# Inverse wavelet transform by pairs of images, six of them inside the attention loop, and a repeated product of constants on TensorE ahead of this loop

## The edit

The inverse transform of the finest level is cut into four pairs of images. Pair 0 is rebuilt in the first block, pair 1 by VectorE during the first projection, pairs 2 and 3 in the first two rounds of the attention loop, each followed by its statistics. GpSimd's parts of the inverse transform go to VectorE, as do its two small subtractions for bias and class rows; the bias product for the second attention (`emb`, `hot`) goes from the second block to the end of the first. TensorE repeats a product of constants (`keep_busy`: 128 x 384, float32r) six times at the end of the first block and nine times at the head of the second, and the bias products of a projection no longer wait for its rows. The images are now loaded into the space of `w1` and `w2`, and `lohi` lies in `xrow`.

```diff
+        lohi = xrow[:, :, :].rearrange("p t d -> p (t d)").rearrange("p (b h r w) -> p b h r w", h=2, r=2, w=P)
+        a1 = sb("a1", [P, B, P], scope=attn0)
+        dlow = sb("dlow", [P, B, P], scope=attn0)
...
-        img = xrow[:, :, :].rearrange("p (b r) w -> p b r w", r=2)
-        lohi = sb("lohi", [P, B, 2, 2, P], scope=tok)
+        img = [a[:, :, :].rearrange("p i j -> p (i j)").rearrange("p (b r w) -> p b r w", r=2, w=2 * P) for a in (w1, w2)]
+        d1 = [dlow] + [sb(f"d1_{k}", [P, B, P], scope=tok) for k in range(1, 3)]
...
+        STATS = ((0, TPB), (TPB, 2 * TPB), (2 * TPB, 4 * TPB), (4 * TPB, 6 * TPB), (6 * TPB, NT))
+
+        def rebuild(dve, i):
+
+            q = slice(2 * i, 2 * i + 2)
+            nc.vector.tensor_tensor(d1[0][:, q, :], d1[0][:, q, :], rep(f1[:, 0, q, 0], 2, P), ALU.mult).then_inc(t["scaled"], 1)
+            dve.wait_ge(t["un2_done"], 1 if i == 0 else 3)
+            nc.vector.tensor_tensor(a1[:, q, 0::2], lh2[:, 0, q, :], lh2[:, 1, q, :], ALU.add).then_inc(t["a1_new"], 1)
+            nc.vector.tensor_tensor(a1[:, q, 1::2], lh2[:, 0, q, :], lh2[:, 1, q, :], ALU.subtract).then_inc(t["a1_new"], 1)
+            dve.wait_ge(t["scaled"], 3 + i)
+            dve.wait_ge(t["a1_new"], 2 * i + 2)
+            nc.vector.tensor_tensor(lohi[:, q, 0, 0, :], a1[:, q, :], d1[0][:, q, :], ALU.add).then_inc(t["low_half"], 1)
+            nc.vector.tensor_tensor(lohi[:, q, 0, 1, :], a1[:, q, :], d1[0][:, q, :], ALU.subtract).then_inc(t["low_half"], 1)
+            dve.wait_ge(t["low_half"], 2 * i + 2)
+            dve.wait_ge(t["d_mid"], 2 if i == 0 else 4)
+            to = hrow[:, :, :].rearrange("p (b r) d -> p b r d", r=2)
+            for odd in range(2):
+                nc.vector.tensor_tensor(to[:, q, :, odd::2], lohi[:, q, 0, :, :], lohi[:, q, 1, :, :], ALU.subtract if odd else ALU.add).then_inc(t["merged"], 1)
+
+        def keep_busy(to, times):
+
+            for _ in range(times):
+                nc.tensor.matmul(to[:, 0:3 * P], ones_r, counters[:, :, :].rearrange("p i n -> p (i n)"), start=True, stop=True)
...
+        def statistics0(dve, i):
+
+            t0, t1 = STATS[i]
+            dve.wait_ge(t["merged"], 2 * -(-t1 // (2 * TPB)))
+            for at in range(t0, t1):
+                nc.vector.bn_stats(stat0[:, at, :], hrow[:, at, :]).then_inc(n0["stat"], 1)
+            for at in range(t0, t1):
+                dve.wait_ge(n0["stat"], at + 1)
+                nc.vector.bn_aggr(mv0[:, at, :], stat0[:, at, :]).then_inc(n0["aggr"], 1)
...
-                pool.wait_ge(s["w_done"], 7)
-                nc.gpsimd.tensor_tensor(d1[:, :, 0, :], d1[:, :, 0, :], rep(f1[:, 0, :, 0], 2, P), ALU.mult).then_inc(s["scaled"], 1)
-                low_part(nc.gpsimd, braw[0:1, :], brow[0:1, :], blow[:, :]).then_inc(c["low"], 1)
-                pool.wait_ge(c["kv_high"], 2)
-                for i, a in enumerate((kc, vc)):
-                    low_part(nc.gpsimd, kvc[:, D * i:D * i + D], a[0:1, :], kvlow[:, i, :]).then_inc(c["kv_low"], 1)
-                pool.wait_ge(s["a1_new"], 6)
-                merge(nc.gpsimd, 1, 1)
+                deviations0(pool, 0)
...
+                dve.wait_ge(c["high"], 1)
+                low_part(nc.vector, braw[0:1, :], brow[0:1, :], blow[:, :]).then_inc(c["row_low"], 1)
+                dve.wait_ge(bias["emb_in"], 16 * 3)
+                nc.vector.tensor_scalar(emb[0:BUCKETS, :], emb[0:BUCKETS, :], 64.0, None, ALU.mult).then_inc(bias["emb"], 1)
...
-                    nc.vector.tensor_tensor(d1[:, :, k, :], d1[:, :, k, :], rep(f1[:, 0, :, k], 2, P), ALU.mult).then_inc(s["scaled"], 1)
+                    nc.vector.tensor_tensor(d1[k][:, :, :], d1[k][:, :, :], rep(f1[:, 0, :, k], 2, P), ALU.mult).then_inc(s["scaled"], 1)
...
-
+                dve.wait_ge(s["scaled"], 2)
+
+                def high_half(q):
+                    nc.vector.tensor_tensor(lohi[:, q, 1, 0, :], d1[1][:, q, :], d1[2][:, q, :], ALU.add).then_inc(s["d_mid"], 1)
+                    nc.vector.tensor_tensor(lohi[:, q, 1, 1, :], d1[1][:, q, :], d1[2][:, q, :], ALU.subtract).then_inc(s["d_mid"], 1)
+
+                high_half(slice(0, 2))
+                dve.wait_ge(c["kvc_ps"], 1)
+                nc.vector.tensor_tensor(kvc[:, :], bank[5][0:1, :], braw[0:1, D:3 * D], ALU.add).then_inc(c["kvc"], 1)
+                rebuild(dve, 0)
+                statistics0(dve, 0)
+                dve.wait_ge(c["kv_high"], 2)
+                for i, a in enumerate((kc, vc)):
+                    low_part(nc.vector, kvc[:, D * i:D * i + D], a[0:1, :], kvlow[:, i, :]).then_inc(c["kv_low"], 1)
                 dve.wait_ge(c["qc_ps"], 1)
                 for m in range(KD):
                     nc.vector.tensor_scalar(qc0[:, m, :], bank[4][:, B * m:B * m + B], bqm[:, m:m + 1], None, ALU.add).then_inc(c["qc"], 1)
-                dve.wait_ge(c["kvc_ps"], 1)
-                nc.vector.tensor_tensor(kvc[:, :], bank[5][0:1, :], braw[0:1, D:3 * D], ALU.add).then_inc(c["kvc"], 1)
-
-                nc.vector.tensor_tensor(lohi[:, :, 1, 0, :], d1[:, :, 1, :], d1[:, :, 2, :], ALU.add).then_inc(s["a1_new"], 1)
-                nc.vector.tensor_tensor(lohi[:, :, 1, 1, :], d1[:, :, 1, :], d1[:, :, 2, :], ALU.subtract).then_inc(s["a1_new"], 1)
-                dve.wait_ge(s["un2_done"], 2)
-                nc.vector.tensor_tensor(a1[:, :, 0::2], lh2[:, 0, :, :], lh2[:, 1, :, :], ALU.add).then_inc(s["a1_new"], 1)
-                nc.vector.tensor_tensor(a1[:, :, 1::2], lh2[:, 0, :, :], lh2[:, 1, :, :], ALU.subtract).then_inc(s["a1_new"], 1)
-                dve.wait_ge(s["a1_new"], 4)
-                nc.vector.tensor_tensor(lohi[:, :, 0, 0, :], a1[:, :, :], d1[:, :, 0, :], ALU.add).then_inc(s["a1_new"], 1)
-                nc.vector.tensor_tensor(lohi[:, :, 0, 1, :], a1[:, :, :], d1[:, :, 0, :], ALU.subtract).then_inc(s["a1_new"], 1)
-                dve.wait_ge(s["a1_new"], 6)
-                for half, hi in ((0, 0), (0, 1), (1, 0)):
-                    merge(nc.vector, half, hi)
+                high_half(slice(2, B))
...
                 pe.wait_ge(s["c2_scaled"], 1)
                 for g in range(2):
-                    nc.tensor.matmul(kvbank[:, g, :], mat("unhaar2"), c2[:, g, :, :], start=True, stop=True).then_inc(s["un2_ps"], 1)
+                    ins = nc.tensor.matmul(bank[2][:, P * g:P * g + P], mat("unhaar2"), c2[:, g, 0:2, :], start=True, stop=True)
+                ins.then_inc(s["un2_ps"], 1)
+                for g in range(2):
+                    nc.tensor.matmul(kvbank[:, g, 0:(B - 2) * 64], mat("unhaar2"), c2[:, g, 2:B, :], start=True, stop=True).then_inc(s["un2_ps"], 1)
+                pe.wait_ge(bias["emb"], 1)
+                nc.tensor.matmul(bank[1][0:H1, :], emb[:, :], hot[:, :], start=True, stop=True).then_inc(bias["brev_ps"], 1)
+                pe.wait_ge(c["brow"], 2)
+                pe.wait_ge(s["un2_done"], 1)
+                keep_busy(bank[2], 6)
...
                     nc.scalar.copy(c2[:, g, :, :], kvbank[:, g, :].rearrange("p (b j) -> p b j", b=B)).then_inc(s["c2_done"], 1)
+                act.wait_ge(l0_in, l0_all)
+                act.wait_ge(c["zero"], 3)
+                high(nc.scalar, braw[0:1, :], brow[0:1, :]).then_inc(c["high"], 1)
                 act.wait_ge(s["c3_ps"], 1)
                 nc.scalar.copy(c3[:, :, :, :].rearrange("p c b j -> p (c b j)"), bank[0][0:64, :]).then_inc(s["c3_done"], 1)
-                act.wait_ge(l0_in, l0_all)
-                act.wait_ge(c["zero"], 3)
                 high(nc.scalar, wqkv[:, :, :], wqkvh[:, :, :]).then_inc(c["high"], 1)
                 high(nc.scalar, wg[:, :, :], wghl[:, :, 0:E]).then_inc(c["high"], 1)
-                high(nc.scalar, braw[0:1, :], brow[0:1, :]).then_inc(c["high"], 1)
                 act.wait_ge(mats_in, 16)
                 high(nc.scalar, mats[:, MATS["ones"][0]:MATS["ones"][0] + 3 * P].rearrange("p (i n) -> p i n", i=3), counters[:, :, :]).then_inc(c["brow"], 1)
+                act.wait_ge(c["row_low"], 1)
+                high(nc.scalar, blow[:, :], brow[32:33, :]).then_inc(c["brow"], 1)
...
-                for g in range(2):
-                    act.wait_ge(s["un2_ps"], g + 1)
-                    nc.scalar.mul(lh2[:, g, :, :].rearrange("p b j -> p (b j)"), kvbank[:, g, :], 0.25).then_inc(s["un2_done"], 1)
-                act.wait_ge(c["low"], 3)
-                high(nc.scalar, blow[:, :], brow[32:33, :]).then_inc(c["brow"], 1)
+                act.wait_ge(s["un2_ps"], 1)
+                nc.scalar.mul(lh2[:, :, 0:2, :], bank[2][:, 0:2 * P].rearrange("p (g b j) -> p g b j", g=2, b=2), 0.25).then_inc(s["un2_done"], 1)
                 act.wait_ge(c["kvc"], 1)
                 for i, a in enumerate((kc, vc)):
                     high(nc.scalar, kvc[:, D * i:D * i + D], a[0:1, :]).then_inc(c["kv_high"], 1)
+                for g in range(2):
+                    act.wait_ge(s["un2_ps"], g + 2)
```

(106 more changed lines are left out.)

## What the kernel has to compute

```python
for _ in range(LEVEL):
    cur, h, v, d = _dwt2(cur)
    details.append((h, v, d))
aw = jax.nn.sigmoid(cur.reshape(B, -1) @ Wa + ba)
rec = cur * aw[:, :, None]
for (h, v, d), (Wd, bd) in zip(reversed(details), det_params):
    flat = jnp.stack([h, v, d], axis=1).reshape(B, -1)
    w = jax.nn.softmax(flat @ Wd + bd, axis=-1)
    rec = _idwt2(rec, h * w[:, 0], v * w[:, 1], d * w[:, 2])
return rec
...
h = h + _L0_attn_ref(_layernorm(h, axis=-1), ...)
```

## Baseline

| what | value |
|---|---|
| time, median of 3 | 707.75 us (707.73 to 709.86) |
| profiled execution, its time | 706.87 us |
| profiled execution, its span | 704.7 us |
| busy in the span: TensorE (matmul) | 612.1 us, 87% |
| busy: VectorE, ScalarE, GpSimd | 491.7, 323.4, 184.9 us |
| mean granted TensorE clock | 0.943 |
| first instruction of the second block | 59.4 us |

### One profiled run, no edit

How to read it: one execution, slowest core, us unless ns; L and a number is a source line. 1 busy time by engine, 2 the same in 40 slices (tenths; PEclk the granted TensorE clock), 3 DMA queues, 4 the chain that set the end, 5 groups by cost and what they waited for, 6 DMA issues and landing times. The chain is left out here.

```text
span 704.7 us, 11297 instructions
## 1 busy us (share of the span) xinstructions
PE 612.1 (87%) x3814; PEld 498.2 (71%) x3814; DVE 491.7 (70%) x1439; ACT 323.4 (46%) x742; POOL 184.9 (26%) x185
## 2 busy tenths in 40 slices
PE   1844899999769999999639899999999869999997
PEld 0512677777539999999626688778877657888785
DVE  4596677667633555555647877787787769998786
ACT  0221344432334445555315555555565527656462
POOL 2253112322423555556256310110020130000000
PEclk9865999999969999999959999999999979999999
DMA  8005800000039545454412000000000000000001
GB/s 286 13 0 204 278 7 2 23 23 16 31 98 285 163 158 157 160 167 140 139 49 66 12 1 2 2 1 1 1 1 2 1 1 0 1 17 15 31 1 60
DMA packets 33387, 46.07 MB, mean 65 GB/s; under 512 B 3859, under 2 KB 26757, under 8 KB 33209
## 3 DMA queue, kind: packets, MB, share of 16 engines
q1 hardware_dynamic: 31736, 41.23, 18.5%
q0 software_dynamic: 1600, 4.21, 1.9%
HBM read 33.80 MB, written 9.50 MB: 61 GB/s over the span
## 5 line engine op out<-in xcount | busy, mean ns | idle before, releaser
L1827 ACT ACTIVATE prob<-sx,low 128x129 f32<-128x129 f32 (+1 forms) x128 | 56.8, 446 | 42.0 <-DVE low L1653 42.0
L1354 ACT ACTIVATE hraw<-kvbank,b1t 128x324 f32<-128x324 f32 x64 | 34.1, 532 | 50.9 <-PE kvbank L230 45.3
L228 PE MATMUL vkbank<-w2h,htl 128*108 128x256 f32 x192 | 54.3, 283 | 0.0
L229 PE MATMUL vkbank<-w2l,hth 128*108 128x256 f32 x192 | 53.8, 280 | 0.0
L230 PE MATMUL vkbank<-w2h,hth 128*108 128x256 f32 x192 | 53.8, 280 | 0.0
L223 POOL TENSOR_TENSOR w1l<-w,w1h 128x2048 fp32r<-128x2048 f32 x7 | 32.3, 4621 | 66.6 <-ACT w1h L220 66.6
L1653 DVE CUSTOM_DVE_ANT_0 sx<-bank,toeplitz 128x129 f32<-128x129 f32 (+1 forms) x128 | 38.2, 356 | 15.7 <-PE bank L1933 15.7
L2219 ACT ACTIVATE hq<-kvbank,shift 128x512 f32<-128x512 f32 x32 | 22.0, 687 | 49.2 <-PE kvbank L230 48.1
L228 PE MATMUL kvbank<-xeh,w1l 128*128 128x324 f32 x128 | 42.7, 334 | 1.9 <-DVE xel L223 1.1
L220 DVE CAST hth<-hraw 128x324 fp32r<-128x324 f32 x64 | 34.2, 543 | 11.2 <-ACT hraw L1354 10.4
L230 PE MATMUL kvbank<-xeh,w1h 128*128 128x324 f32 x128 | 40.4, 316 | 0.0
(11 more groups left out here) (467 smaller groups left out, 1937.2 us busy)
## 6 DMA issues: line engine op xcount, KB each, us to landing
w<-in_L_ffn_W SPq DMA_DIRECT2D x16, 1024.0 KB, 8.2
xe<-expert_in SPq DMA_DIRECT2D x8, 324.0 KB
expert_in<-zrow SPq DMA_DIRECT2D x10, 256.0 KB
xrow<-in_x SPq DMA_DIRECT2D x2, 1024.0 KB, 7.3
xrow<-hrow SPq DMA_DIRECT2D x4, 512.0 KB
w<-in_L_ffn_w SPq DMA_DIRECT2D x2, 1024.0 KB, 9.0
out<-xrow SPq DMA_DIRECT2D x8, 256.0 KB
expert_out<-ys SPq DMA_DIRECT2D x8, 216.0 KB
```

Of the source, the lines that this page charges most:

```text
L228: nc.tensor.matmul(to, wl, xh, start=start, stop=False)
L229: nc.tensor.matmul(to, wh, xl, start=False, stop=False)
L1354: nc.scalar.activation(hraw[:, m % RING, :], kvbank[:, m % 2, 0:MT * MR], ACT.Gelu, bias=b1t[:, bass.ds(e * KF + m, 1)]).then_inc(s["gelu" ...
L1827: ins = nc.scalar.activation(prob[:, h, at:at + n], sx[i][:, at:at + n], ACT.Exp, bias=low[:, i, t:t + 1], scale=-1.0, accum_out=total[slo ...
```

## Timing with the edit

Faster: a run takes 1.7% less time than it did.

The changed kernel takes 696.56 us (median of 4, 695.55 to 697.0) against 708.77 us (4 runs, 707.73 to 709.86) before: a ratio of 0.9825, 95% interval 0.9802 to 0.9849. Measured again beside other kernels it took 694.95 us against 709.25 us, 0.9782 (0.9755 to 0.9808). The profiled execution took 697.0 us.

What follows compares the result with a forecast made beforehand. It took a chain through VectorE's rebuilding to bound the head, and TensorE from about 100 us. About 11.5 us gained at the loop's entry, less about 1 in round 1, became 11 us: 696.5 us, 8 in 10 between 692.5 and 702.

Steps and rivals of the forecast that it cites:

- The first block ends near 50.5 us instead of 59.1: Chain ahead of the second block: less rebuilding and no GpSimd product end the first block 8.6 us sooner.
- 8 us less of rebuilding: End of the first block: joining two images instead of eight shrinks the tail from about 14 to about 6 us.
- 3 us that stay or come in: End of the first block: high halves of six images, class rows and first statistics still take some 3 us.
- Three joins take 6.20 us: End of the first block before the change: VectorE's three joins over all eight images take 6.20 us, until 59.1.
- GpSimd's product gone brings 2 to 3 us: First block: without GpSimd's 4.68 us product beside VectorE's 64x256 sum, the last joins and sums start 2 to 3 us sooner.
- Normalisation starts at once, another 2.7 us: Head of the second block: with statistics and deviations already done, ScalarE's first normalisation gains another 2.7 us.
- Repeated products give 1 us through the clock, less their own 1 to 2: First projection: repeated products may recover 1 us from TensorE's low clock, less their own 1 to 2 us.
- Round 0 has room, round 1 loses about 1 us: Attention loop: VectorE gets about 5 us more per pair; round 0 absorbs it free, round 1 loses about 1 us.
- The other side: rotations held up, the clock falls again, the whole gain goes: First projection and two rounds: rebuilding delays rotations 4 us each, TensorE's clock falls, giving 711 us; no separate chance given.
- What the head gives should reach the end: From about 100 us TensorE is the limit, so the whole gain ahead of the loop should remain at the end.

## Review

### Why the time came out as predicted, and which steps did not

The main cause is that six of the eight images are no longer rebuilt in the chain ahead of the first normalisation: two are rebuilt in the first projection, and four (not six) inside the loop, in rounds 0 and 1. With all four pairs rebuilt ahead again, and all else as changed, the first normalisation started 7.5 us later and the kernel took 703.68 us, against 696.91 for a variant measured beside it that only leaves out the repeated products, and 696.56 for the changed kernel measured apart. Some of this time is a clock that rose later: the projection, too, became 2.3 us longer in that run. The second cause is that GpSimd no longer works beside VectorE's coarse sums: with its two long operations put back the kernel took 697.75 us against 694.95 side by side, and that start came 3.5 us later. If the two add, they are 11.0 of the 11.8 us by which the first normalisation moved (26.59 to 14.78 us behind VectorE's scaling of the coarsest bands, a mark that all traces have). Both together were not tried, and the other 0.8 us were not taken apart.

- *The first block ends near 50.5 us instead of 59.1.* Right in size: the next stage starts at 50.89 instead of 59.41. The terms named for it give less, though: 8 us less of rebuilding, 3 us that stay or come in, and 2 to 3 us for GpSimd's product are 7 to 8, not the 8.6 written down. The engine was wrong too. The prediction had VectorE end the block; VectorE was done at 49.39, and GpSimd ended it at 50.56, as one of its operations on two columns took 2.25 us between VectorE's long ones, against 0.22 us for the same operation at 52.86.
- *Three joins take 6.20 us.* Only part of that is joining. The three took 3.93, 1.21 and 1.21 us, and the first stood beside GpSimd's own join, which ended at 55.77. GpSimd's join in the timeline, and VectorE's three (shortest, median and longest in ns):

```profile
53.43 2.34 POOL L310 TENSOR_TENSOR hrow<-lohi 128x1024 f32<-128x1024 f32 x1
```

```profile
L310 DVE TENSOR_TENSOR hrow<-lohi x3: 1212/1212/3931, 52.9 to 57.9; 128x1024 f32<-128x1024 f32 x3
```

  So GpSimd's work also stretched the last joins, by 2.7 us. The change took it away as well; no run put it back, and what it was worth is not known.
- *GpSimd's product gone brings 2 to 3 us.* The effect was right, the operation was not. A product of 128x1024 alone held up only the first of two sums (1.65 us). By the row that the prediction quotes, the product (35.82 + 4.68) had ended at 40.50, before the sum of 2.56 us began at 40.70; that sum stood beside the subtraction of the bias row (40.46 to 42.97). Both together slow the sums by 3.4 us (1.65 + 2.56 against 0.42 + 0.41).
- *Normalisation starts at once, another 2.7 us.* Right: it came 2.95 us behind the start of the block before, and with the start now. No run tried this alone, and the statistics and GpSimd's deviations now lie inside the first block, which they end.
- *Repeated products give 1 us through the clock, less their own 1 to 2.* This is the term that was mis-sized, with the wrong sign of the net. From the normalisation to the first rotation the chain became 1.84 us shorter (11.86 to 10.02). The products hold 0.5 to 0.9 us of it: without them this stretch took 10.56 and 10.82 us, in two profiles, against 10.02 and 9.91 with them, and the time was 0.35 and 0.87 us higher; only the second pair was measured side by side, and its runs overlap. The products cost 1.0 us ahead of the rows' low part (the part that VectorE splits off and the projection waits for) and give back 1.5 to 1.9 in the projection, which without them runs its first half at clock 0.50. This return is not safe: with all images rebuilt ahead, TensorE idled for 12.83 us before the products instead of 4.99, the clock stayed at 0.50 up to 66 us, and the stretch took 12.34 us with them. The prediction also left out that the bias products no longer wait: before, the first product of rows began at 67.02, 1.05 us behind the low part's end at 65.97; since, at 55.64, 0.1 us behind its end at 55.54. This part was read from the traces, not tried alone; without the repeated products the stretch was still 1.0 to 1.3 us shorter than before, which fits. The loop's entry gained 13.3 us instead of 11.5; the prediction's own terms make 10.3 to 11.3 (8.6 and 2.7, less 0 to 1).
- *Round 0 has room, round 1 loses about 1 us.* Right in kind. The statistics that round 0 held before took 3.24 us (79.27 to 82.51), not 3.6. VectorE still idled 1.57 us in round 0 and not at all in round 1, which lost 0.45 us and had it back by the seventh rotation.
- *The other side: rotations held up, the clock falls again, the whole gain goes.* Not so in the changed kernel, whose clock was 1.00 from 62 to 74 us. In two of seven profiles of it and its variants the clock did fall in round 0 (0.58 and 0.60 over 4 us), and the second rotation came 1.3 to 1.4 us later for it. The same kernel without the repeated products had this in one of two profiles, so it differs from execution to execution.
- *What the head gives should reach the end.* This step failed for the profiled pair: of 13.3 us at the loop's entry, 9.6 were left. About 1.3 us went in the experts, 1.1 up to the second attention's first softmax (the clock stood at 0.52 over 357 to 359 us there), and 1.4 in a spell at half clock behind it. But the profiled execution of before (706.87 us) was faster than all four timed runs, and that of the changed kernel the slowest of its four (697.0). The medians measured side by side differ by 12.2 us and in another set by 14.3, so much of this is the execution and not the kernel. The last spell stood in five of seven profiles of the changed kernel and its variants, again in one of two of the same kernel without products, and not in the single profile of before; whether the change makes it more frequent stays open.

So the agreement of the predicted 696.5 us and the measured 696.56 is partly luck. The prediction took 11 us off a time of 707.75; measured were 12.2 us, off 708.77. A gain about 1 us too small and a starting time 1 us too low cancel, and in the other set, 694.95 us against 709.25, the gain was 14.3.

### What to carry to other kernels

Where a stage works on all of its items before the next may begin on the first, look at what the first item alone needs, and at the idle time that the consumer's loop has on the same engine: here about 9 us of rebuilding found room in a projection and two rounds that cost 0.45 us, for a time. Before an operation is called harmless because its engine is idle, look at the durations of the other engine's neighbours: two operations on GpSimd stretched two sums on the critical path from 0.8 to 4.2 us. A filler that is to raise the clock has to be weighed with its own time at the low clock: here 1.0 us was paid for 1.5 to 1.9, and in one variant for nothing.

### What the runs showed of the hardware

GpSimd and VectorE held each other up in both directions. With GpSimd's product alone put back, VectorE's 64x256 sum started at 38.24 and ended at 39.89, 0.27 us behind that product (34.94 + 4.68 = 39.62); two multiplications on VectorE that started within the product took 2.34 us, as they do without it (2.34 us). In the kernel before, the first of VectorE's last joins (128x1024) ended at 56.85, 1.08 us behind GpSimd's join, and took 3.93 us where the next two took 1.21. And in the changed kernel GpSimd's operation on two columns took 2.25 us, to 49.48, ending 0.09 us behind VectorE's last long subtraction, and 0.22 us at 52.86, where VectorE waited; with all images rebuilt ahead it took 2.99 us, and again ended 0.09 us behind an operation of VectorE.
The Trainium skill ("SBUF — State Buffer", "Who interferes with whom") states that a VectorE instruction with two inputs in SBUF contends with a GpSimd instruction that reads SBUF. These rows agree, with 0.41 against 1.65 and 2.56 us, 1.21 against 3.93 us, and 0.22 against 2.25 us.

TensorE's clock rose at different times in otherwise equal stretches: without the repeated products TensorE was busy for all of 56 to 59 us at 0.50, while in the changed kernel 54 to 62 us had 0.93. A spell of half clock also came up in the middle of a stage (0.78 and 0.88 in two windows of 5 us), where TensorE had been busy for 3.10 of 5 us; the kernel before had 1.00 in the same work, with 2.92 of 5 us busy. Of two profiles of one kernel, the one without the repeated products, one had this spell and the other did not.
